# Second attention: queries and keys rotated together in tiles of matching halves, moved into query and key tiles by four ScalarE copies a head

### What does this kernel compute?

```python
def _rotate_half(x):
    x1, x2 = jnp.split(x, 2, axis=-1)
    return jnp.concatenate((-x2, x1), axis=-1)

q = (h @ wq + bq).reshape(b, s, H, HD).transpose(0, 2, 1, 3)   # H = 16, HD = 128, s = 512
k = (h @ wk + bk).reshape(b, s, H, HD).transpose(0, 2, 1, 3)
v = (h @ wv + bv).reshape(b, s, H, HD).transpose(0, 2, 1, 3)
q = q * cos + _rotate_half(q) * sin
k = k * cos + _rotate_half(k) * sin
scores = jnp.einsum('bhqd,bhkd->bhqk', q, k) / math.sqrt(HD)   # then causal mask, softmax
out = jnp.einsum('bhqk,bhkd->bhqd', probs, v)                  # then @ wo + bo
```

### Which lines change?

Each pair of heads' query and key weights is laid out anew when the halves are made, so that a projection yields the first halves of a head's queries and keys in one bank (queries on partitions 0 to 63, keys on 64 to 127) and the second halves in the other. `rope(s)` multiplies each bank by sine and by cosine at full height, and subtracts or adds into `rp` without crossing partitions: six VectorE operations a head in all four batches. `rope_move(h)` then puts the four quarters of `rp` into `qr` by ScalarE, and the scores wait for the last of them through `rope_q`. GpSimd's additions of the last batch are gone. The sine table's sign and scale, and the biases in the new order (`bqk`), are prepared once. Ring loads are issued by the step in which the buffer's last use falls. In the diff, hunks with only names and declarations are left out.

```diff
@@ -126,6 +126,13 @@
         return [(H2 // G2 - 1, t) for t in range(T)]
     g, k = divmod(s - G2 - 3, G2)
     return [(g, t) for t in {0: (0, 1), 1: (2,), 2: (3,), 3: ()}[k]] if 0 <= g < H2 // G2 - 1 else []
+
+
+def last_use(chunk):
+
+
+    kind, i, s = chunk
+    return {"v": G2 * i + G2 - 2, "qk": 2 * i, "wo": s + 2 if s < STEPS - 1 else s}.get(kind, STEPS)
 
 
 def ring_a_units(s):
@@ -372,7 +379,7 @@
             return a.rearrange("p (a n) -> p a n", a=2)
 
 
-        rother = (halves(rtmp), halves(turned_in))
+        sines = (rtmp, turned_in)
         pf_off = ((0, P, 3 * P, 6 * P), (more0 + 3 * P, 14 * P, more0, 10 * P))
 
         def pf_at(h, t):
@@ -443,10 +450,31 @@
             mem = mem_first if first else mem_later
             dl_out, du_out = (mem_first.dl, mem_first.du) if alone else (mem_later.dl, mem_later.du)
 
+            def raw_part(m, i, n):
+
+
+                raw = raw_at(m)
+                if CHUNKS[mine[m]][0] != "qk":
+                    return raw[:, CH // n * i:CH // n * (i + 1)]
+                z, j = divmod(i, n // 2)
+                k = 2 * KC // (n // 2)
+                return raw.rearrange("p (h c z d) -> p z h c d", c=2, z=2, d=P // 2)[:, z, k * j:k * (j + 1)]
+
+            def pair_part(m, half, i, n):
+
+                to = pair[:, m % NPAIR, half]
+                if CHUNKS[mine[m]][0] != "qk":
+                    return to[:, CH // n * i:CH // n * (i + 1)]
+                z, j = divmod(i, n // 2)
+                k = 2 * KC // (n // 2)
+                return to.rearrange("p (h z c d) -> p z h c d", c=2, z=2, d=P // 2)[:, z, k * j:k * (j + 1)]
+
+            def as_part(m, a):
+
+                return a if CHUNKS[mine[m]][0] != "qk" else a.rearrange("p (h c d) -> p h c d", c=2, d=P // 2)
+
             mine = list(range(NCH_ALONE)) if alone else list(range(NCH_ALONE, NCH)) if first else []
             fxt = ht if alone or first else htx
-            by_pool = POOL_ROPE if scan_beside else (0, 1)
-            by_dve = [w for w in range(2) if w not in by_pool]
             spa = spa_alone if alone else spa_later
 
 
@@ -594,8 +622,12 @@
                         sp.dma_start(xt[:], x[nxt]).then_inc(s_["x_in"], 16)
                     if attend:
                         sp.dma_start(x2s, x2_d[0]).then_inc(s_["x2_in"], 16)
-                        for n in range(PRE, CHUNK_AT["w1", 2]):
+                        for n in range(PRE, NRING):
                             load_chunk(n)
+                        for s in range(STEPS):
+                            for n in range(NRING, CHUNK_AT["w1", 2]):
+                                if last_use(CHUNKS[n - NRING]) == s:
+                                    load_chunk(n)
                         if scan_beside:
                             sp.wait_ge(s_["y_acc"], NUNIT)
                         sp.dma_start(be2s[0:NEXP], be2).then_inc(s_["be2_in"], 16)
@@ -786,10 +818,7 @@
 
                     def scores(h):
 
-                        if by_pool:
-                            pe.wait_ge(s_["rope_f"], len(by_pool) * (h + 1))
-                        for w in by_dve:
-                            pe.wait_ge(s_["a_free"], a_pos["qk", h, w] + 1)
+                        pe.wait_ge(s_["rope_q"], 4 * (h + 1))
                         for u in range(2):
                             bank_b()
                             for j in range(2):
@@ -977,11 +1006,11 @@
                             if m == 0:
                                 pe.wait_ge(s_["neg_ident"], 1)
                             for q in range(KC):
-                                n, c = KC * m + q, slice(D * q, D * (q + 1))
+                                n = KC * m + q
                                 if n >= len(SPLIT_BANKS):
                                     pe.wait_ge(s_["pe_lo"], n + 1 - len(SPLIT_BANKS))
-                                nc.tensor.matmul(split_bank(n), identf[:], raw_at(m)[:, c], start=True, stop=False)
-                                nc.tensor.matmul(split_bank(n), negb, pair[:, m % NPAIR, 0, c], start=False,
+                                nc.tensor.matmul(as_part(m, split_bank(n)), identf[:], raw_part(m, q, KC), start=True, stop=False)
+                                nc.tensor.matmul(as_part(m, split_bank(n)), negb, pair_part(m, 0, q, KC), start=False,
                                                  stop=True).then_inc(s_["pe_split"], 1)
 
                         for i, m in enumerate((QC, 0, 1)):
@@ -1218,7 +1247,11 @@
                         act.wait_ge(s_[f"raw_in{m % NRAW}"], 16 * (m // NRAW + 1))
                         if m >= NPAIR:
                             act.wait_ge(s_[f"pair_out{m % NPAIR}"], 16 * (m // NPAIR))
-                        nc.scalar.activation(pair[:, m % NPAIR, 0], raw_at(m), ACT.Copy).then_inc(s_["ch_hi"], 1)
+                        if CHUNKS[mine[m]][0] == "qk":
+                            nc.scalar.activation(pair_part(m, 0, 0, 2), raw_part(m, 0, 2), ACT.Copy).then_inc(*own.one())
+                            nc.scalar.activation(pair_part(m, 0, 1, 2), raw_part(m, 1, 2), ACT.Copy).then_inc(s_["ch_hi"], 1)
+                        else:
+                            nc.scalar.activation(pair[:, m % NPAIR, 0], raw_at(m), ACT.Copy).then_inc(s_["ch_hi"], 1)
                         if m:
                             pair_out(m - 1)
                             if m - 1 + NRAW < len(mine):
@@ -1249,6 +1282,18 @@
                     def states_in(step):
 
                         return [i // NU for i in scans[step] if i and i % NU == 0] if step < len(scans) else []
+
+                    def rope_move(h):
+
+
+                        half = P // 2
+                        for i in range(2):
+                            act.wait_ge(s_["a_free"], a_pos["qk", h, i] + 1)
+                            if h >= 2 and i == 0:
+                                act.wait_ge(s_["b_full"], 2 * (h - 1))
+                            for w in range(2):
+                                nc.scalar.activation(qr[half * i:half * (i + 1), h % 2, w],
+                                                     rp[half * w:half * (w + 1), i], ACT.Copy).then_inc(s_["rope_q"], 1)
 
                     def decays(step):
 
@@ -1356,7 +1401,16 @@
                         stage_hi(2)
                         nc.scalar.activation(identb[:], identf[:], ACT.Copy).then_inc(*own.one())
                         nc.scalar.activation(causb[:], causf, ACT.Copy).then_inc(*own.one())
-                        nc.scalar.activation(ropet[:], ropet[:], ACT.Copy, scale=SCALE2 ** 0.5).then_inc(*own.one())
+                        nc.scalar.activation(ropet[:, 0], ropet[:, 0], ACT.Copy, scale=SCALE2 ** 0.5).then_inc(*own.one())
+                        half = P // 2
+                        for z, c in ((0, SCALE2 ** 0.5), (half, -SCALE2 ** 0.5)):
+                            sine = ropet[z:z + half, 1]
+                            nc.scalar.activation(sine, sine, ACT.Copy, scale=c).then_inc(*own.one())
+                        for i in range(2):
+                            for c, name in enumerate(("bq2", "bk2")):
+                                nc.scalar.activation(bqk[half * c:half * (c + 1), i],
+                                                     col(name, 0, H2)[half * i:half * (i + 1)],
+                                                     ACT.Copy).then_inc(*own.one())
                         nc.scalar.activation(nega[:], col("a_log", 0, EC * DS), ACT.Exp).then_inc(s_["stage_hi"], 1)
                         for m in range(3, NCH_ALONE):
                             chunk_hi(m)
@@ -1417,6 +1471,8 @@
                                 act.wait_ge(s_["o_rest"], h + 1)
                                 nc.scalar.activation(op_at(h // G2)[:, 1, h % G2], PS[:, 7], ACT.Identity,
                                                      bias=col("bv2", h)).then_inc(s_["o_lo"], 1)
+                            if s < H2:
+                                rope_move(s)
                             if joined and s == STEPS - 2:
                                 inv_root(lnx, STATS_X)
                             if joined and s == STEPS - 1:
@@ -1666,14 +1721,6 @@
                         for s in range(STEPS):
                             if s:
                                 inputs(scans[s])
-                            for i, w in enumerate(by_pool if s < H2 else ()):
-
-                                pool.wait_ge(s_["rope_in"], len(by_pool) * s + i + 1)
-                                pool.wait_ge(s_["a_free"], a_pos["qk", s, w] + 1)
-                                if s >= 2:
-                                    pool.wait_ge(s_["b_full"], 2 * (s - 1))
-                                nc.gpsimd.tensor_tensor(halves(qr[:, s % 2, w]), halves(rp[:, w]), rother[w],
-                                                        ALU.add).then_inc(s_["rope_f"], 1)
                             if s == 0:
                                 if scan_beside:
```

(53 more changed lines are left out.)

### Where does the old version spend its time?

How to read it: one execution, slowest core, us unless ns; L and a number is a source line. 1 busy time by engine, 2 the same in 40 slices (tenths; PEclk the granted TensorE clock), 3 DMA queues, 4 the chain that set the end, 5 groups by cost and what they waited for, 6 DMA issues and landing times. The chain is left out here.

```text
span 2676.9 us, 28385 instructions
## 1 busy us (share of the span) xinstructions
PE 2225.4 (83%) x9976; PEld 999.0 (37%) x9976; DVE 1842.8 (69%) x2613; ACT 1322.8 (49%) x2269; POOL 1056.9 (39%) x500
## 2 busy tenths in 40 slices
PE   3467566799978888899987888899987888899989
PEld 1222112355543223445543223345543223455544
DVE  5678885899974654899974663899974663544431
ACT  6445554565552555565552455465552455243431
POOL 2677871476632011376633011376643011211121
PEclk7777768899998999899998999899998999899989
DMA  5585521422214102322215102222215002211111
GB/s 203 175 224 198 184 72 32 176 81 95 95 53 84 45 17 79 119 95 86 87 59 98 44 9 84 100 98 95 95 56 105 33 13 87 91 48 64 63 60 64
DMA packets 74366, 238.48 MB, mean 89 GB/s; under 512 B 10912, under 2 KB 27808, under 8 KB 55024
## 3 DMA queue, kind: packets, MB, share of 16 engines
q1 hardware_dynamic: 48880, 152.76, 19.0%
q10 hardware_dynamic: 25344, 83.90, 9.4%
HBM read 190.35 MB, written 41.68 MB: 87 GB/s over the span
## 5 line engine op out<-in xcount | busy, mean ns | idle before, releaser
L2142 DVE TENSOR_REDUCE nm<-PS 128x1 f32<-128x512 f32 x512 | 333.1, 681 | 201.7 <-PE PS L1024 200.4
L1622 POOL TENSOR_TENSOR ys<-ys,region 128x1024 f32<-128x1024 f32 x128 | 340.6, 2662 | 256.0 <-DVE region L1843 256.0
L1633 POOL TENSOR_TENSOR region<-region 128x1024 f32<-128x1024 f32 x128 | 375.5, 2935 | 70.9 <-DVE region L1825 33.2
L1516 ACT ACTIVATE region<-PS 128x1024 f32<-128x1024 f32 x256 | 257.9, 1022 | 234.8 <-PE PS L1035 230.7
L414 PE MATMUL PS<-ht,pair 128*128 128x512 bf16 x768 | 302.9, 394 | 76.5 <-PEq L431 25.5
L415 PE MATMUL PS<-ht,pair 128*128 128x512 bf16 x768 | 301.6, 393 | 0.0
L416 PE MATMUL PS<-ht,pair 128*128 128x512 bf16 x768 | 301.0, 392 | 0.0
L1024 PE MATMUL PS<-region 96*128 96x512 bf16 x512 | 215.2, 428 | 84.5 <-DVE nm L2142 82.3
L1839 DVE TENSOR_TENSOR_SCAN region<-region 128x1024 f32<-128x1024 f32 x96 | 273.7, 2851 | 0.7 <-POOL region L1633 0.7
L1035 PE MATMUL PS<-region 99*128 99x512 bf16 x512 | 204.9, 421 | 38.3 <-ACT region L1516 36.7
L1293 ACT ACTIVATE region<-PS 128x512 f32<-128x512 f32 (+1 forms) x192 | 100.8, 525 | 224.6 <-PE PS L783 219.1
(11 more groups left out here) (230 smaller groups left out, 4185.7 us busy)
## 6 DMA issues: line engine op xcount, KB each, us to landing
pair<-pair_d SPq DMA_DIRECT2D x96, 1024.0 KB, 4.9
region<-xd_d ACTq DMA_DIRECT2D x128, 256.0 KB, 3.4
pair<-chunks ACTq DMA_DIRECT2D x24, 1024.0 KB, 7.4
pair_d<-pair ACTq DMA_DIRECT2D x24, 1024.0 KB, 4.8
region<-stk_d SPq DMA_DIRECT2D x120, 128.0 KB, 5.5
stk_d<-region SPq DMA_DIRECT2D x20, 384.0 KB, 2.9
xt<-x SPq DMA_DIRECT2D x4, 1024.0 KB, 6.3
x_d<-xt SPq DMA_DIRECT2D x4, 1024.0 KB, 4.4
```

Source lines behind the costliest of these rows:

```text
L1516: nc.scalar.activation(pt1[:, n % 2, q - 1:q + 1], src, ACT.Exp, scale=SCALE1).then_inc(*Bf.one())
L1622: nc.gpsimd.tensor_tensor(y, y, mem.bx[:, i % 2], ALU.add).then_inc(s_["y_acc"], 1)
L1633: nc.gpsimd.tensor_tensor(mem.bx[:, i % 2], mem.du[:, NE * u:NE * (u + 1)], mem.bb[:, s % 2].unsqueeze(1).to_broadcast([P, NE, S]), ALU.mu ...
L2142: nc.vector.tensor_reduce(nm1[:, c % 2, i:i + 1], src, AX.X, ALU.max, negate=True).then_inc(*Af.one())
```

### How fast was the old version?

| | |
|---|---|
| median of 3 runs | 2682.27 us (2680.32 to 2683.39) |
| time of the profiled execution | 2678.82 us |
| its span | 2676.9 us |
| TensorE busy | 2225.4 us (83%) |
| VectorE busy | 1842.8 us (69%) |
| ScalarE busy | 1322.8 us (49%) |
| GpSimd busy | 1056.9 us (39%) |
| mean granted TensorE clock | 0.905 |

### What happened to the run time?

Change in run time: +2.1%.

The kernel after takes 2741.97 us (2741.77 to 2743.05), beside 2681.3 us for the kernel before on the same chip. The ratio of the runs is put at 1.0214, 95% interval 1.0198 to 1.0229; the two medians as they stand give 1.0226. It is 2.0 to 2.3% slower, about 60 us; the profiled execution's span grew from 2676.9 to 2740.0 us.

The account below looks back on a forecast made before the run. VectorE and TensorE were taken to limit together beside a scan, TensorE alone in the last attention. Scanned attentions -3 us in all, the last +13, set-up about +1 made +11 us: 2693 us, 8 in 10 between 2668 and 2716.

Parts of the forecast that it names:

- both engines limit beside a scan: In the three attentions beside a scan VectorE (265.3 of 280 us busy) and TensorE (258.2) limit together; in the last, TensorE alone.
- The chain of turn copy, low half and four copies: Before the scores of heads 2, 6, 10, 14, 15: about 3.2 us new wait beside a scan, 2.6 us in the last attention.
- The step that failed first: TensorE's new waits before scores were charged as 17 us a scanned attention and 13 us in the last, with no clock term.
- The step that failed second: In each scanned attention, VectorE shedding 24 us was to recover about 18 of TensorE's 21.8 us of idle.
- The set-up: Preparing the new layout, split into halves, was to add about 1 us.
- The sum: Three scanned attentions -3 us in all, the last +13 us, set-up about +1 us: +11 us, 2693 us; slower had chance 0.58.

### Why was the prediction wrong?

The main cause of the 60 us is the place of the four ScalarE copies. They stand last in ScalarE's step, and TensorE's next instruction, the scores, needs them. In front of them stands ScalarE's copy of TensorE's last turn (its transposition of a part of the probabilities), which must wait for that turn, and beside a scan also the low half of the output, which must wait for the matmul just ahead of the turn. Twenty times a run, before the scores of heads 2, 6, 10, 14 and 15 of four attentions, no projection fills that gap: TensorE waited 2.94 or 3.52 us. All waits for the copies add up to 68.0 us, and behind the long ones TensorE ran partly at its lower clock, which shows as 26.6 us more busy time for the same 9976 matmuls. VectorE's relief gave only about 12 us back in each of three stages, by what is left of their growth once waits and slower scores are taken off. With the same copies ahead of the turn's copy, and the same ScalarE busy time, the kernel took 2670.3 us: 72 us less than the changed one, and 0.56% less than the kernel before (2684.25 us in the runs beside it).

The prediction was 2693 us (2668 to 2716); it had the right sign, and the time fell outside the range. Point by point:

- That both engines limit beside a scan and TensorE alone in the last attention: this held. With less work on VectorE and nothing else changed a scanned stage got about 10 us shorter; with the waits added on TensorE all stages got longer, though VectorE went from 265.3 busy us of 280 to 243.5 of 305.
- The chain of turn copy, low half and four copies before the scores of five heads: this held, head for head. It was put at 3.2 us a head and 17 us a scanned stage, measured 17.8 us; at 13 us in the last attention, measured 14.7 us. The copies were sized too short: 0.5 us each by the distance between other ScalarE operations, 2.05 us for four. They took 626 ns each, 2.58 us for four. The height made no difference to one copy: 626 ns for 64 partitions, and 629 ns for 128 in the kernel with two copies. The Trainium skill, ScalarE: Activation LUTs, section Rules for kernel authors, budgets about 0.3 us for an ACTIVATE whose bias is a pointer operand, and about 0.83 ns an element; for 512 elements that makes an estimate of 0.72 us. The copies are given no such bias, and the trace has 0.63 us, which decides.
- The step that failed first: a wait of TensorE was priced at its own length. Behind fourteen of the twenty long waits the granted clock fell for a moment (0.66 or 0.50 in the mean of the next 5 us, a mix of the two levels, 2.4 and 1.2 GHz, or the lower one alone), and the scores took 3.8 to 5.2 us instead of 2.55 us. Behind the other six it stayed at 1.00, and they took 2.65 us. All scores of a stage together took 5.6 to 7.4 us longer, where the clock had been at 0.98 in the mean of a scanned stage and 1.00 in the last attention. With two full-height copies in the same place and waits of 1.51 and 2.09 us, three of twenty were followed by such scores, and the time fell by 56 us where the waits shrank by 31 us. With the four copies ahead of the turn's copy the waits were 0.95 us at most, and none was followed by such scores. The Trainium skill, TensorE: Matmul & The Clock Gate, section What's actually happening, says that the array's clock is halved by default and that activity lifts this; by that rule an idle engine pays twice, and the trace agrees: every slow group of scores stands right behind a wait.
- The step that failed second: relief of VectorE was to recover 18 of TensorE's 21.8 us of idle a stage. Alone, without any copy, it made the stage 9.8 us shorter and the kernel 31 us faster. About 10 of the 21.8 us lie behind the last scores (from 1351.2 to 1385 us TensorE was busy 24.2 us of 33.8), and there nothing was recovered: from the last scores of one stage to the first of the next it took 369.0 us with relief and 369.4 us without. The prediction took that idle for recoverable with the rest; it stays when VectorE has less to do. In both kernels 6.5 us of it ended with ScalarE's two halves of the output.
- The set-up, put at 1 us, costs about 2 us alone (ratio 1.0011, 1.0001 to 1.0022). In the profiled execution of the changed kernel the first scores came 7.6 us late, with the set-up alone 1.9 us; the rest was not isolated.
- The sum, in spans. A scanned stage was to be about 1 us shorter and grew by 10.8, 11.9 and 13.5 us: for the middle one 17.8 us of waits and 5.6 us of slower scores, less 11.5 us recovered. The last was to grow by 13 us and grew by 23.0 us: 14.7 us of waits, 7.0 us of slower scores, 1.3 us of other. With 7.6 us at the start and -3.7 us elsewhere this makes 63.1 us. That is 52 us over the forecast of +11 us: about 26 us are the slower scores, 18 us the relief that didn't come, 4 us the longer copies and 4 us the rest.

### What carries over to other kernels?

When an operation moves to another engine, look at its place in that engine's order rather than at that engine's busy share: what stands ahead of it there, and what waits for it. The same 2.58 us of copies a head cost 72 us more behind a hand-over from TensorE than before it. Price a wait of a saturated TensorE at its length plus the clock that it may lose, and before counting idle as recoverable, see on which side of the last dependent instruction it lies.

### What did the runs show of the hardware that was not expected?

- A wait of 2.94 or 3.52 us in a stage at full clock was followed by a spell at the lower clock in fourteen cases of twenty: ten of twelve waits of 3.52 us, four of eight of 2.94 us. Of the shorter waits with two full-height copies, three of twelve of 2.09 us were followed by one, and none of eight of 1.51 us.
- With these two copies ten runs lay between 2670.1 and 2687.6 us. The fastest had a mean granted clock of 0.914, the other nine 0.905 to 0.907; the profiled execution was one of the others, so where the fastest gained is open.
- ScalarE copies of 64x512 and 128x512 float32 values in SBUF took 626 and 629 ns, so cutting a tile by partitions more than doubled the price: 2.58 us for four, 1.15 us for two.
